# Softmax maxima sent within SBUF, scores seven units ahead, and a shorter ramp in an attention and mixture-of-experts kernel

### Which function is being tuned?

```python
x = L0_attn_x                                   # (32, 256, 128) f32
xn = _layernorm(x, axis=-1)
# attention: 16 heads of 8, rotary positions, causal window of 64
q, k, v = split(xn @ Wqkv.T);  q, k = rope(q), rope(k)
scores = where(allow, einsum('bhqd,bhkd->bhqk', q, k) / sqrt(8), -inf)
a = softmax(scores) @ v  ->  @ Wproj.T + bproj
# experts: 8 of 128 -> 512 -> 128, top 2 of the gates, exact gelu
gates = xn @ gate_w.T + gate_b;  w, idx = top_k(gates, 2);  w = softmax(w)
f = sum_e w_e * (gelu(xn @ w1[e] + b1[e]) @ w2[e] + b2[e])
return x + a + f
```

### Which lines change?

The turned maxima go from `mT` to the three rows of `QK` in six DMAs within SBUF, instead of one DMA to a DRAM tensor and two DMAs back; the step `mget`, the tensor `Md` and the semaphores `d_v` are gone. The plain scores run 7 units ahead instead of 9, the stages of queries and keys stand two quarters later relative to the units that use them, and the ramp has 20 quarters instead of 22. `mput` stands at the start of a quarter, two quarters ahead of its use. The load of a later batch's queries and keys is no longer held back into the expert stage. The output bank of odd expert units is 6 instead of 5, and the scatters are spread over the quarters in other proportions.

```diff
-AHEAD = 9
-FIRST = -22
-FREE = NP
+AHEAD = 7
+FIRST = -20
-SPREAD = (1.0, 1.05, 2.0, 1.8)
+SPREAD = (2.0, 1.05, 1.8, 1.2)
...
-    first = ((), (), (), (("yT", -7),))
-    middle = ((("add", 20), ("out", -4), ("mput", 4), ("residual", -8)), (("hi", 19),),
-              (("norm_y", -6), ("rest", 18), ("mget", 2), ("expand", 2)), (("rope", 21), ("mid", 17)))
-    late = ((("turn_qk", 20), ("lo", 16), ("write", 16)), (("turn_o", -5), ("write", 15)),
-            (("qk", 22), ("turn_y", -6), ("vload", 6), ("msplit", 6)), (("lo", 17), ("load", 13), ("proj", -7), ("turn_m", 5)))
+    first = ((), (), (("mput", 2),), (("yT", -7),))
+    middle = ((("rest", 16), ("out", -4), ("residual", -8)), (("rope", 19), ("mid", 15)),
+              (("norm_y", -6), ("add", 18), ("expand", 2)), (("hi", 17),))
+    late = ((("qk", 20), ("msplit", 4)), (("turn_o", -5), ("turn_m", 3), ("lo", 15), ("load", 11)),
+            (("turn_qk", 18), ("turn_y", -6), ("lo", 14), ("write", 14), ("vload", 6)), (("write", 13), ("proj", -7)))
...
         if q == 4 * CUT - 1:
-            held = [o for o in order if o in (("load", (q + 13) // 4), ("vload", (q + 5) // 4))]
+            held = [o for o in order if o == ("vload", CUT + 1)]
...
-                    e.wait_ge(d_m[b % 2], 32 * (b // 2 + 1))
+                    e.wait_ge(d_m[b % 2], 96 * (b // 2 + 1))
...
-                    bk = 4 + s
+                    bk = 4 + 2 * s
...
                     e.activation(mT[:, s2, :], ps[0:96, 5, 0:64].bitcast(bf16), ACT.Copy).then_inc(a_mt, 1)
                     e.wait_ge(a_mt, b + 1)
-                    if b >= 2:
-                        e.wait_ge(d_m[s2], 32 * (b // 2))
-                    e.dma_start(Md[s2], mT[:, s2, :]).then_inc(d_v[s2], 16)
-                elif what == "mget":
-                    b = a[0]
-                    s2 = b % 2
-                    e.wait_ge(d_v[s2], 16 * (b // 2 + 1))
                     if b >= NQ:
                         e.wait_ge(e_st, 4 * (b - NQ) + 4)
                     for g in range(2):
-                        e.dma_start(QK[64 * g + 48:64 * g + 51, b % NQ, 0, :],
-                                    Md[s2].rearrange("(a h) q -> a (h q)", a=3)[:, g * 2048:(g + 1) * 2048]
-                                    ).then_inc(d_m[s2], 16)
+                        for i in range(3):
+                            r = 64 * g + 48 + i
+                            e.dma_start(QK[r:r + 1, b % NQ, 0, :].rearrange("o (h q) -> o h q", q=P),
+                                        mT[32 * i + 16 * g:32 * i + 16 * g + 16, s2, :]).then_inc(d_m[s2], 16)
```

More of the change, by code:

```diff
@@ L118, in put @@
         for what, d in stages[q % 4]:
-            if what in ("lo", "write") and (d == (17 if what == "lo" else 16)) != ((q + d) // 4 < SOON):
+            if what in ("lo", "write") and (d == (15 if what == "lo" else 14)) != ((q + d) // 4 < SOON):
                 continue
[L122 to L128, removed]
+            if 0 <= (q + d) // 4 < NP:
                 order.append((what, (q + d) // 4))
@@ L179, in schedule @@
                 order.append(("count", k))
-        maxima(q)
         if q == 4 * CUT - 1:
-            held = [o for o in order if o in (("load", (q + 13) // 4), ("vload", (q + 5) // 4))]
+            held = [o for o in order if o == ("vload", CUT + 1)]
             order = [o for o in order if o not in held]
@@ L228, in attention_moe_kernel @@
     Vd = nc.dram_tensor("values", (NT * P, P), f32).ap()
-    Md = nc.dram_tensor("maxima", (2, 3 * 32, P), bf16).ap()
     Xs = nc.dram_tensor("slots_x", (NE * CAP + (NS - 64) * SL, W), f32).ap()
@@ L365, in attention_moe_kernel @@
         d_m = [semaphore(f"d_m{i}") for i in range(2)]
-        d_v = [semaphore(f"d_v{i}") for i in range(2)]
         d_e = [semaphore(f"d_e{i}") for i in range(4)]
@@ L625, in _ @@
                     e.wait_ge(p_rt, 10 * k_ + 6)
-                    e.wait_ge(v_rb, (routed(k_) + 9 + 21) // 4 + 1)
+                    e.wait_ge(v_rb, (routed(k_) + 9 + 19) // 4 + 1)
                     for i, mat in enumerate((onesb, upper)):
@@ L790, in _ @@
                     s = i % 2
-                    bk = 4 + s
+                    bk = 4 + 2 * s
                     e.wait_ge(a_gel, 4 * i + 4)
-                    for sem, v in (b5 if s else b4):
+                    for sem, v in (b6 if s else b4):
                         e.wait_ge(sem, v)
@@ L801, in _ @@
                     if s:
-                        b5 = [(v_y, vy(i) + 1)]
+                        b6 = [(v_y, vy(i) + 1)]
                     else:
@@ L1100, in _ @@
                     m = halves(i)
-                    e.tensor_tensor(yb[:, i % 4, 0:m, :], ps[:, 4 + s, 0:m * P].rearrange("p (j d) -> p j d", j=m),
+                    e.tensor_tensor(yb[:, i % 4, 0:m, :], ps[:, 4 + 2 * s, 0:m * P].rearrange("p (j d) -> p j d", j=m),
                                     b2b[:, i % NW, :].unsqueeze(1).broadcast_to((P, m, P)), ALU.add).then_inc(v_y, 1)
@@ L1200, in _ @@
                     if b >= 2:
-                        e.wait_ge(d_v[s2], 16 * (b // 2))
+                        e.wait_ge(d_m[s2], 96 * (b // 2))
                     e.activation(mT[:, s2, :], ps[0:96, 5, 0:64].bitcast(bf16), ACT.Copy).then_inc(a_mt, 1)
                     e.wait_ge(a_mt, b + 1)
-                    if b >= 2:
-                        e.wait_ge(d_m[s2], 32 * (b // 2))
-                    e.dma_start(Md[s2], mT[:, s2, :]).then_inc(d_v[s2], 16)
-                elif what == "mget":
-                    b = a[0]
-                    s2 = b % 2
-                    e.wait_ge(d_v[s2], 16 * (b // 2 + 1))
                     if b >= NQ:
```

### What does the profiler show before the change?

One profiled execution on the slowest core, in us unless ns is written; L12 is line 12 of the kernel. 1 busy time (PEld: TensorE's weight loads), 2 busy tenths in 40 slices (PEclk: granted clock), 3 DMA queues, 4 the chain that ended last, 5 costly groups with the idle time before them and its releaser, 6 DMA issues.

```text
span 756.6 us, 26358 instructions
## 1 busy us (share of the span) xinstructions
PE 652.8 (86%) x10179; PEld 522.0 (69%) x10179; DVE 485.1 (64%) x1312; ACT 357.5 (47%) x686; POOL 377.4 (50%) x489
## 2 busy tenths in 40 slices
PE   6678998878788777798889989999999999998785
PEld 3556666555556555565667879999999999895554
DVE  7778986877777787767668534444444445444674
ACT  1355765454455444455546534444444444444453
POOL 2864675655455445455551244555455545443423
PEclk8799999999999999999989999999999999998997
DMA  9579768666776765556658678777777777774868
GB/s 271 170 211 262 197 182 216 191 192 178 199 207 181 202 183 150 157 179 174 185 170 229 175 217 240 225 233 234 253 225 236 240 243 226 229 228 131 272 201 256
DMA packets 156235, 157.92 MB, mean 209 GB/s; under 512 B 20224, under 2 KB 131096, under 8 KB 156112
## 3 DMA queue, kind: packets, MB, share of 16 engines
q1 hardware_dynamic: 141576, 135.29, 62.3%
q0 software_dynamic: 8416, 17.51, 7.0%
q10 hardware_dynamic: 6120, 3.43, 1.6%
HBM read 102.19 MB, written 58.61 MB: 213 GB/s over the span
## 4 chain that ended last, share of the span: by engine, by line
PE 54%; DVE 20%; issue 10%; DMA 8%; another core or an unknown queue 3%; SPq 2%; POOL 1%; ACT 1%; ACTq 0%; DVEq 0%
PE ps L797 14%; PE ps L784 13%; DVE mx L1045 7%; PE ps L674 5%; PE ps L732 4%; PE ps L667 4%; DVE rc L1029 3%; DMA xn<-slots_x 3%; DMA maxima<-mT 2%; PE ps L651 2%; PE ps L770 2%; DMA xn<-chosen_y 2%; PE ps L709 2%; PE ps L716 2%
## 5 line engine op out<-in xcount | busy, mean ns | idle before, releaser
L1045 DVE TENSOR_REDUCE mx<-ps 128x8 f32<-128x1024 f32 x128 | 156.6, 1223 | 94.9 <-PE ps L674 58.6
L1348 POOL DMA_INDIRECT chosen_y<-xn,to x135 | 129.7, 960 | 140.0 <-DVE xn L1107 114.4
L1227 ACT ACTIVATE PT<-ps 128x1024 f32<-128x1024 f32 x128 | 130.9, 1022 | 118.4 <-PE ps L716 115.1
L1342 POOL DMA_INDIRECT slots_x<-xn,pos x128 | 128.4, 1004 | 115.7 <-PE ps L716 99.2
L1249 ACT ACTIVATE hb<-ps,xn 128x256 f32<-128x256 f32 x284 | 112.6, 462 | 146.5 <-PE ps L784 143.2
L797 PEld LDWEIGHTS ps<-xn,hb 128*128 128x128 f32 x1080 | 131.8, 193 | 3.6 <-ACT hb L1249 0.2
L797 PE MATMUL ps<-xn,hb 128*128 128x128 f32 x1080 | 132.7, 276 | 0.0
L784 PE MATMUL ps<-xn 128*128 128x256 f32 (+1 forms) x568 | 129.7, 372 | 0.0
L784 PEld LDWEIGHTS ps<-xn 128*128 128x128 f32 x568 | 99.7, 192 | 10.1
L732 PE MATMUL ps<-PT,V 128*32 128x64 f32 (+1 forms) x3072 | 89.5, 248 | 3.4 <-issue 2.8
L1101 DVE TENSOR_TENSOR xn<-ps,xn 128x256 f32<-128x256 f32 x71 | 29.1, 410 | 79.5 <-PE ps L797 79.3
(11 more groups left out here) (150 smaller groups left out, 891.8 us busy)
## 6 DMA issues: line engine op xcount, KB each, us to landing
xn<-experts SPq DMA_DIRECT2D x71, 578.0 KB
QK<-stack SPq DMA_DIRECT2D x128, 192.0 KB
stack<-sp SPq DMA_DIRECT2D x64, 192.0 KB
xn<-slots_x SPq DMA_DIRECT2D x64, 132.0 KB
stack<-sp SPq DMA_DIRECT2D x64, 128.0 KB
xn<-chosen_y SPq DMA_DIRECT2D x32, 256.0 KB, 5.2
stack<-sp SPq DMA_DIRECT2D x64, 64.0 KB
Vc<-values SPq DMA_DIRECT2D x32, 128.0 KB
```

The costliest lines, as they stand in the source:

```text
L1045: e.tensor_reduce(mo[:, :, :, c, t], ps[:, 0:2, :].rearrange("p g (h k) -> p g h k", k=P), AX.X, ALU.max, negate=True).then_inc(v_mx, 1)
L1227: e.activation(PT[:, u % 2, :], ps[:, stb(u):stb(u) + 2, :].rearrange("p c k -> p (c k)"), ACT.Exp, scale=SCALE).then_inc(a_exp, 1)
L1342: e.indirect_dma_start(out=Xs, out_offset=bass.IndirectOffsetOnAxis(ap=pos[:, n, u:u + 1], axis=0), in_=xn[:, u, :], in_offset=None).then_ ...
L1348: e.indirect_dma_start(out=Ys, out_offset=bass.IndirectOffsetOnAxis(ap=to[:, i % 4, j:j + 1], axis=0), in_=yb[:, i % 4, j, :], in_offset=N ...
```

### How fast was the old version?

| what | value |
|---|---|
| runs | 763.65, 763.75, 769.82 us |
| the profiled execution | 758.52 us, span 756.6 us, mean granted clock 0.966 |
| TensorE, VectorE, ScalarE, GpSimd busy | 86%, 64%, 47%, 50% |
| DMA packets under 512 B | 20224 |
| stretch 300 to 380 us (steady quarters) | TensorE 66.27, VectorE 57.88, ScalarE 41.06 us busy of 80, DMA share 0.62 |
| stretch 500 to 550 us (experts) | TensorE 49.93 us busy of 50 |
| stretch 682 to 722 us (quarters after the experts) | TensorE 32.18 us busy of 40, DMA share 0.62 |
| stretch 722 to 756 us (the end) | TensorE 22.95, VectorE 20.56 us busy of 34, DMA share 0.85 |

### What was expected?

Bounds: alternating maxima and matmuls in the ramp, order of work in the steady stretch, late turned maxima in the tail. Gains of 3 (ramp) + 3 (tail) + 2 (experts) + 1.5 (steady), about 9.5 us, gave 754 us, between 743 and 765.

### Did it help?

The kernel now needs 13.8% more time.

The changed kernel takes 869.09 us (median of 10 runs, 863.04 to 878.81) against 763.70 us for the kernel before in the runs beside it. The ratio is 1.138, with a 95% interval of 1.134 to 1.143. Medians are over all executions counted and ratios over those not marked as slow, so the two can differ a little. The profiled execution has a span of 865.5 us, 108.9 us more than before.

The account below looks back on a forecast made before the run.

Parts of the forecast that it names:

- six issues of about 0.27 us, some 1.6 us: Tail: the single hop's six issues, about 0.27 us each, stand one behind the other, some 1.6 us of issue.
- The other side: ScalarE: 0.9 us more issues per unit ahead of an exponential, 29 us lost, about 783 us; slower by over 1%: 0.13.
- The landing: Tail: the single hop's rows land in 4 to 5 us, counted with the issues against about 5.2 us of quarters.
- The ramp, 4.5 us: Before the first transposed scores: two quarters fewer, worth 4.5 us; two maxima moved behind the experts cost perhaps 1.5 us.
- The experts' stage: Expert stage: the held load leaves the queue, so the 4.5 us wait for slots shrinks by 2 us.
- The tail, 3 us: Tail: half of TensorE's 6.1 us wait for the turned maxima is won, 3 us.
- The steady stretch, 1 to 2 us of gain: Steady stretch between ramp and tail: it keeps its work and gains 1 to 2 us at most.

### Why was the prediction wrong?

**The main cause.** The changed kernel takes 869.09 instead of 763.70 us because six DMA issues within SBUF hold ScalarE's queue for 3.7 to 4.9 us in a batch (256 rows, four quarters of the list) of some 17 us, and the exponential that TensorE waits for stands behind them. With two DMAs of three rows in place of the six of one row and nothing else of the change undone, the kernel took 782.42 us (1.020 times its kernel before, instead of 1.138), and TensorE's wait for the exponential fell from 72.8 to 7.6 us. With the six issues alone put into the kernel before, in its old order, one execution took 840.72 us against 768.98 us.

**The step that failed: "six issues of about 0.27 us, some 1.6 us".** The 0.27 us were taken from another kind of DMA, the load of three rows from DRAM. An issue from SBUF to one row of SBUF takes 0.61 us, so that the six hold the queue for 3.8 us in the median batch, over twice the term. In 12 of the 32 batches the second of the six takes 1.0 to 1.8 us, and the hold goes up to 4.9 us (4.82 us in the batch at 325 us). The trace of the kernel before had a row of a nearer kind, from the constant rows of ones that are sent within SBUF in the ramp:

```profile
L1220 ACTq DMA_DIRECT2D QK<-cb_s x8: 734/744/887, 46.1 to 63.7; - x8
```

By this row the six would have been 6 x 0.74 = 4.5 us, more than the 3.4 us that a quarter lasted.

**The other side was named, but too small.** The prediction's strongest way to a slower kernel was that the longer issues ahead of an exponential are not absorbed, at 0.9 us a batch and 783 us. That was the mechanism; but the hold grew by 2.9 us in the median batch, and by 4.0 us at 325 us (over the 0.32 + 2 x 0.27 us for the store and the two loads of before). It also left out TensorE's clock: in the batches around 350 us, 2.5 us of the 4.1 us lost per batch are idle time, and 1.6 us are longer busy time, with a clock of 0.87 instead of 0.96. Over the span, the same matmuls were busy for 58.7 us longer.

**The landing was sized about right.** 4 to 5 us were counted for it. From the start of the last issue the rows landed after 1.71 and 4.39 us in two batches with the six issues on SyncE's queue, and after 4.59 and 5.91 us in two batches with the two larger DMAs. With those two DMAs TensorE waited 1.8 us for the rows over the whole span, where it had waited 6.1 us before; so two quarters of lead are nearly enough as long as the issues are not delayed. In the changed kernel itself there is no such wait, but its quarters are also longer.

**The ramp, 4.5 us, did not come.** The first masks of the transposed scores, the matmuls with which TensorE begins them, start at 68.55 us, before at 67.31 us. The six issues hold the queue here too, for 3.86 us, and a copy of turned tiles that TensorE needs stands behind them (timelines of ScalarE and TensorE, changed kernel):

```profile
61.23 3.86 ACTq L1199 DMA_DIRECT2D QK<-mT  x6
```

```profile
66.72 1.70 PE L590 MATMUL ps<-wv_s,xnT 128*128 128x136 f32 x6 [3.96 <-ACT xnT L1131]
68.55 0.61 PE L699 MATMUL ps<-cb_s 64*128 64x256 bf16 x4
```

But the term was too large by itself. With all six issues moved to SyncE's queue the masks start at 65.96 us, with three of them there at 65.16 us, and with two larger issues on ScalarE at 67.42 us, where they wait 2.4 us for the last of the constant rows of ones, whose issue comes right behind those two. So no run shows more than 2.2 of the 4.5 us. Part of it goes with a later start: the first maximum starts at 47.00 us before, and at 47.9 to 49.1 us in these four kernels; why was not tried.

**The experts' stage: right in kind.** 2 us were counted for the load that no longer stands in the queue there. TensorE's wait for slots fell from 4.5 to 1.0 us; in all five kernels with the new order (the changed one and four that differ from it in how the maxima are sent) it is 0.7 to 1.3 us, in the three with the old order (the kernel before, and the same with six or two issues put into it) 3.6 to 6.7 us. From the first to the last expert matmul it is 256.3 instead of 261.2 us, and 255.8 to 260.7 us in the five against 261.2 to 264.6 us in the three. Which part of the change does it, the load, the output bank or the spread of the scatters, was not tried.

**The tail, 3 us, was not seen.** From the last expert matmul to the end it is 86.4 us (74.7 before), for there too the issues hold ScalarE's queue. With two issues it is 74.9 us: the wait for the maxima's rows there fell from 5.3 to 1.5 us, but the exponential (2.1 us, none before) and VectorE's `ys` and `xr` (6.2 instead of 4.7 us) are waited for in its place.

**The steady stretch, 1 to 2 us of gain, was where most was lost.** From the first masks to the first expert matmul it lasts 454.3 instead of 353.4 us, some 101 of the 108.9 us, and a batch went from 13.0 to 17.1 us in the windows compared. With two issues in the new order a batch took 13.7 us there, and the whole stretch 376.9 us; with two issues in the old order the stretch took 363.9 us, in one execution of each. The intervals of the two kernels' ratios overlap, though: 1.020 (1.012 to 1.028) and 1.015 (1.010 to 1.020). So what of the last 2% belongs to the new order was not settled.

### What carries over to other kernels?

Price a DMA issue by a row of the same kind, ends and shape included: one hop instead of two, and fewer bytes, say nothing about the time for which the issuing queue is held. An engine that computes and issues should have its issues counted into its stage, one behind the other, against the time between two of its deadlines; where they don't fit, make fewer and larger DMAs before moving them, since a queue that works in order passes the delay on to whatever stands behind. And a wait of TensorE that returns in every batch costs more than its length once the clock falls behind it.

### What did the runs show of the hardware?

An issue on ScalarE's queue took 0.27 us from DRAM to three rows, 0.32 us from 96 partitions to DRAM, 0.61 us from 16 partitions to one row within SBUF, and 0.72 us from 48 partitions to three rows within SBUF. Three times the data thus cost 0.11 us more of issue: here the number of DMAs counted, not the bytes. Of six in a row one was often longer: in the changed kernel the second, in 12 of 32 batches, with up to 1.83 us; with the six behind the exponential or on SyncE's queue often a later one. Why was not tried. The activation behind the six began only when the last had ended (329.99 us behind 4.82 us from 325.07). The Trainium skill, "Perfetto Trace Analysis", section "DMA Instruction — HWDGE (DVE, Sync)", says that the time shown for such an instruction covers the generating of its descriptors and not the moving of the data, and that its sequencer is free for the next one only at the end of it; the trace agrees with it. The Trainium skill, "DMA: Bandwidth & Descriptors", section "Issuing engines are not separate DMA queues", calls the time that a sequencer needs to start a DMA usually small beside the DMA itself. For one DMA the runs agree: an issue of 0.59 us on SyncE's queue stands beside a landing 1.71 to 4.39 us after its start. Six of them in a row, 4.82 us at 325 us, are longer than that landing.

The granted clock of TensorE fell from 1.00 to 0.50, the lower of its two levels, after an idle stretch of 3.36 us that ended at 331 us, and was back at 0.99 in the window from 335 to 337 us. In the seven batches of the kernel before, where TensorE's longest wait was 1.2 us, the clock was 0.96; in the seven with two issues, where it was 0.7 us, the clock was 1.00.
